# Retention values computed transposed for two heads at a time, with the context's block form built on the chip

**Profiler page.** How to read it: one execution, slowest core, us unless ns; L and a number is a source line. 1 busy time by engine, 2 the same in 40 slices (tenths; PEclk the granted TensorE clock), 3 DMA queues, 4 the chain that set the end, 5 groups by cost and what they waited for, 6 DMA issues and landing times. The chain is left out here.

```text
span 1132.8 us, 37502 instructions
## 1 busy us (share of the span) xinstructions
PE 956.0 (84%) x12758; PEld 747.6 (66%) x12759; DVE 811.2 (72%) x2243; ACT 570.9 (50%) x1229; POOL 651.1 (57%) x773
## 2 busy tenths in 40 slices
PE   3656789999999989999999988169999999999800
PEld 2444567777776767667767666158888888888700
DVE  4768677987777777777775553548887888888755
ACT  0322425555455444544555553156676666766535
POOL 0655546668787868858787442724444444444444
PEclk9778879999999999989999985579999999999955
DMA  8142212122222222211222200322121222222167
GB/s 260 26 107 51 54 29 42 47 58 59 60 56 66 51 49 67 61 43 47 58 50 57 58 22 18 77 54 61 56 63 56 58 57 60 58 58 58 38 221 231
DMA packets 154807, 76.58 MB, mean 68 GB/s; under 512 B 76096, under 2 KB 144064, under 8 KB 154688
## 3 DMA queue, kind: packets, MB, share of 16 engines
q1 hardware_dynamic: 134288, 44.86, 16.7%
q0 software_dynamic: 8704, 17.97, 4.8%
q10 hardware_dynamic: 11696, 12.08, 3.4%
HBM read 46.40 MB, written 28.48 MB: 66 GB/s over the span
## 5 line engine op out<-in xcount | busy, mean ns | idle before, releaser
L1504 POOL TENSOR_TENSOR prod_ev<-e_sb,q_v 128x512 f32<-128x512 f32 x256 | 292.7, 1173 | 89.5 <-ACT e_sb L859 89.5
L1559 POOL DMA_INDIRECT token_halves<-w_new,tok_i x144 | 140.2, 973 | 38.1 <-issue 30.9
L1097 DVE TENSOR_TENSOR prod_qk<-q_v,QKV 128x2048 f32<-128x2048 f32 x64 | 145.7, 2277 | 6.1 <-ACT q_v L851 6.1
L1528 POOL DMA_INDIRECT routed_rows<-xe,pos x128 | 127.7, 998 | 37.6 <-issue 37.6
L905 ACT ACTIVATE q<-XT,tab 128x256 f32<-128x256 f32 x256 | 97.0, 490 | 103.8 <-PE XT L623 103.8
L654 PE MATMUL ST<-ctx_bd,sm 128*64 128x16 f32 x2048 | 137.0, 213 | 3.6 <-issue 3.6
L654 PEld LDWEIGHTS ST<-ctx_bd,sm 128*64 128x64 f32 x2048 | 130.7, 144 | 9.1 <-issue 5.0
L1406 DVE TENSOR_TENSOR prod_ev<-prod_qk,prod_ev 128x1024 f16<-128x1024 f32 x72 | 88.2, 1225 | 55.7 <-ACT prod_ev L986 55.7
L995 ACT ACTIVATE prod_qk<-QKV,silu_scale 128x512 f32<-128x512 f32 x144 | 98.8, 687 | 57.2 <-PE QKV L759 56.3
L759 PE MATMUL QKV<-k_t,w_hl 128*128 128x256 f16 x864 | 118.5, 274 | 0.1
L759 PE MATMUL ST<-k_t,w_hl 128*128 128x256 f16 x864 | 118.4, 273 | 0.0
(11 more groups left out here) (159 smaller groups left out, 1859.5 us busy)
## 6 DMA issues: line engine op xcount, KB each, us to landing
w_new<-routed_rows SPq DMA_DIRECT2D x72, 130.0 KB
prod_ev<-token_halves SPq DMA_DIRECT2D x16, 512.0 KB, 4.9
x_sb<-x SPq DMA_DIRECT2D x32, 128.0 KB, 2.5
x_res<-x SPq DMA_DIRECT2D x128, 32.0 KB
head_rows<-o_n SPq DMA_DIRECT2D x32, 128.0 KB, 1.8
o_t<-head_rows SPq DMA_DIRECT2D x64, 64.0 KB
ctx_sb<-ctx SPq DMA_DIRECT2D x32, 128.0 KB, 2.4
ctx_bd<-ctx SPq DMA_DIRECT2D x64, 64.0 KB, 2.4
```

Source lines behind the costliest of these rows:

```text
L1097: eng.tensor_tensor(prod_qk[:, u, :, :].rearrange("p d (i j) -> p d i j", j=NH), q.unsqueeze(3).to_broadcast([P, HD, NH, NH]), k.unsqueeze ...
L1504: ins = eng.tensor_tensor(prod_ev[:, u, q, :, :, 0:HD], e_sb[:, it.slot(2), u, 64 * q:64 * q + 64].rearrange("p (i j) -> p j i", j=4).unsq ...
L1528: eng.indirect_dma_start(out=xs, out_offset=bass.IndirectOffsetOnAxis(ap=pos[:, r, 2 * u + k:2 * u + k + 1], axis=0), in_=xe[:, r, u, k, : ...
L1559: eng.indirect_dma_start(out=halves, out_offset=bass.IndirectOffsetOnAxis(ap=tok_i[:, s, u:u + 1], axis=0), in_=yw[:, s, u, :], in_offset= ...
```

**Timings so far.**

| | us |
|---|---|
| median of 3 runs | 1144.25 (1135.02 to 1151.54) |
| profiled execution, its own time | 1134.67 |
| its span in the profile | 1132.8 |
| TensorE busy (matmul) | 956.0 (84%) |
| TensorE busy (weight load) | 747.6 (66%) |
| DVE busy | 811.2 (72%) |
| GpSimd busy | 651.1 (57%) |
| ScalarE busy | 570.9 (50%) |

**Computes.**

```python
q = _xpos(split(Q, HEAD), downscale=False)
k = _xpos(split(K, HEAD), downscale=True)
v = split(V, HEAD)                       # Q = x after the first norm, K = V = ctx
D = _decay_mask(S, _gammas(HEADS))
scores = jnp.einsum('bhsd,bhtd->bhst', q, k) * D[None]
out = jnp.einsum('bhst,bhtd->bhsd', scores, v)
```

**Change tried.**

`ret_values` is turned round. The stationary operand is now a slice of `ctx_bd` for two heads (32 columns) and the moving one the masked scores of these two heads (128 columns). The result is transposed (feature by token, both heads' tokens against both heads' features), 16 matmuls per block, and lands in the second bank of `ST`. ScalarE copies this bank to `rt`, and `own_heads` multiplies `rt` as stationary operand with a constant selection matrix (8 matmuls of 64 columns), which turns it back and keeps each head's own part. ScalarE fills `ctx_bd` from `ctx_sb`, which was loaded already; the separate transfers and their ring of four buffers go, and two buffers stay. The order of the operations in a step, their lags, and the waits that follow from that order are new on TensorE, ScalarE, DVE and GpSimd.

```diff
+        **{f"head{n}": (p[:, None] // NH % 2 == n) & (p[:, None] // (2 * NH) == np.arange(S) // HD % 4)
+                       & (p[:, None] // HD % 2 == np.arange(S) // (4 * HD)) & (p[:, None] % HD == np.arange(S) % HD) for n in range(2)},
...
-    PE_LAGS, ACT_LAGS, DVE_LAGS, POOL_LAGS, SP_LAGS = 14, 13, 14, 11, 12
-    CTX_LAG, HEADS_LAG, BD_LAG = 9, 7, 11
+    PE_LAGS, ACT_LAGS, DVE_LAGS, POOL_LAGS, SP_LAGS = 13, 12, 14, 12, 9
+    CTX_LAG, HEADS_LAG = 9, 8
...
-        ctx_bd = sb("ctx_bd", [RING, 2, 2, P])
+        ctx_bd = sb("ctx_bd", [2, 2, NH, 2, HD])
+        rt = sb("rt", [2, 2, 2, S])
...
+                    wait(it, cb_ready, RING)
                     eng.dma_start(ctx_sb[:, r, :, :], ctx_duos[it.number()]).then_inc(ctx_in[r], 16)
-                if it := at(BD_LAG):
-
-                    r = it.slot(RING)
-                    wait(it, o_done[1], RING)
-                    for b in range(2):
-                        eng.dma_start(ctx_bd[S * b:S * b + S, r, :, b, :], ctx_rows[it.number()][b]).then_inc(bd_in[r], 16)
...
-            def ret_values(it, u):
-
-                wait(it, sm_ready[u])
-                if u == 0:
-                    wait(it, sm_ready[1])
-                    wait_ring(it, bd_in, per=32)
-                for h in range(NH):
-                    mm = eng.matmul(RET[S * u:S * u + S, :].rearrange("p (b c) -> p b c", b=2)[:, :, HD * h:HD * h + HD],
-                                    sm[:, u, h, :], ctx_bd[:, it.slot(RING), u, :, HD * h:HD * h + HD],
-                                    start=True, stop=True)
-                mm.then_inc(o_done[u], 1)
+            def ret_values(it):
+
+                wait(it, cb_ready)
+                wait(it, sm_ready[0])
+                wait(it, sm_ready[1])
+                for u in range(2):
+                    for q in range(2):
+                        for g in range(4):
+                            n = 2 * (4 * q + g)
+                            mm = eng.matmul(ST[QUARTER * g:QUARTER * g + QUARTER, 512 + P * (2 * q + u):512 + P * (2 * q + u) + P],
+                                            ctx_bd[:, it.slot(2), u, n:n + 2, :, :].rearrange("p h b d -> p (h b d)"),
+                                            sm[:, u, n:n + 2, :].rearrange("p h t -> p (h t)"), start=True, stop=True)
+                mm.then_inc(ov_done, 1)
+
+            def own_heads(it):
+
+                wait(it, rt_ready)
+                for h in range(2):
+                    for q in range(2):
+                        for u in range(2):
+                            mm = eng.matmul(RET[S * u:S * u + S, :].rearrange("p (b q g h d) -> p b q g h d", b=2, q=2, g=4, h=2)[:, :, q, :, h, :],
+                                            rt[:, q, u, h, :], const(f"head{h}"), start=True, stop=True)
+                mm.then_inc(o_done, 1)
...
+            def blocks(it):
+
+                wait_ring(it, ctx_in)
+                wait(it, ov_done, 2)
+                for b in range(2):
+                    ins = eng.copy(ctx_bd[S * b:S * b + S, it.slot(2), :, :, b, :],
+                                   ctx_sb[S * b:S * b + S, it.slot(RING), :, :].rearrange("p u (h d) -> p u h d", d=HD))
+                ins.then_inc(cb_ready, 1)
+
+            def ret_across(it):
+
+                wait(it, ov_done)
+                wait(it, o_done, 1)
+                eng.copy(rt[:, :, :, :, :].rearrange("p q u h t -> p (q u h t)"), ST[:, 512:1024]).then_inc(rt_ready, 1)
...
-                wait(it, o_done[u], 1)
+                wait(it, ov_done, 1)
                 eng.tensor_tensor(sm[:, u, :, :], ST[:, :].rearrange("p (h t) -> p h t", t=S),
```

More of the change, by code:

```diff
@@ L353, in build @@
         kt_done, qt_done = sem("kt_done"), sem("qt_done")
-        st_done, o_done, sm_ready = ([sem(f"{n}{u}") for u in range(2)] for n in ("st_done", "o_done", "sm_ready"))
+        st_done, sm_ready = ([sem(f"{n}{u}") for u in range(2)] for n in ("st_done", "sm_ready"))
+        ov_done, o_done, cb_ready, rt_ready = (sem(n) for n in ("ov_done", "o_done", "cb_ready", "rt_ready"))
         kt_ready, q8_ready = sem("kt_ready"), sem("q8_ready")
@@ L378, in build @@
         x_in, ctx_in, routed_out = (ring_sem(n) for n in ("x_in", "ctx_in", "routed_out"))
-        bd_in, y_in = (ring_sem(n) for n in ("bd_in", "y_in"))
+        y_in = ring_sem("y_in")
         chain, padi_ready, table_ready = sem("chain"), sem("padi_ready"), sem("table_ready")
@@ L569, in half_over @@
                 wait(it, own_ready)
-                wait_last(it, n_duo, (on_ready, 2), (rden_ready, 2), (cnt_ready, 12), (lg_ready, 10), (posf_ready, 12), (m_ready, 1), (two_ready, 1))
+                wait_last(it, n_duo, (on_ready, 3), (lg_ready, 10), (m_ready, 1), (cnt_ready, 12), (two_ready, 1), (rden_ready, 3), (posf_ready, 12))
                 eng.matmul(OVER, const("half_over"), m_own[:, :], start=True, stop=True).then_inc(half_done, 1)
@@ L583, in sums @@
                 if u == 0:
-                    wait_last(it, n_duo, (two_ready, -1), (on_ready, 1), (rden_ready, 1), (cnt_ready, 11), (lg_ready, 9), (posf_ready, 11), (m_ready, 0))
+                    wait_last(it, n_duo, (on_ready, 1), (lg_ready, 8), (m_ready, -1), (cnt_ready, 10), (two_ready, -1), (rden_ready, 1), (posf_ready, 10))
                 else:
-                    wait_last(it, n_duo, (posf_ready, 10), (m_ready, -1), (two_ready, -1), (on_ready, 1), (rden_ready, 1), (cnt_ready, 11), (lg_ready, 9))
+                    wait_last(it, n_duo, (on_ready, 1), (lg_ready, 8), (m_ready, -1), (cnt_ready, 10), (two_ready, -1), (rden_ready, 1), (posf_ready, 10))
                 for j in range(4):
@@ L595, in residual @@
                 wait_ring(it, y_in, per=96)
-                wait_last(it, n_duo, (res1_ready, 1), (x2t_ready, 6))
+                wait_last(it, n_duo, (res1_ready, 1), (x2t_ready, 5))
                 eng.matmul(Y, const("first"), bo_sb[:, :], start=True, stop=False, skip_group_check=True)
@@ L669, in gates @@
                 wait(it, x2t_ready)
-                wait_last(it, n_duo, (posf_ready, 2), (m_ready, -9), (two_ready, -9), (on_ready, -7), (rden_ready, -7), (cnt_ready, 3), (lg_ready, 1))
+                wait_last(it, n_duo, (on_ready, -6), (lg_ready, 1), (m_ready, -8), (cnt_ready, 3), (two_ready, -8), (rden_ready, -6), (posf_ready, 3))
                 for u in range(2):
@@ L679, in ranks @@
                 wait(it, cnt_ready, 1)
-                wait_last(it, n_duo, (two_ready, -11), (on_ready, -9), (rden_ready, -9), (cnt_ready, 1), (lg_ready, -1), (posf_ready, 1), (m_ready, -10))
+                wait_last(it, n_duo, (on_ready, -8), (lg_ready, -1), (m_ready, -10), (cnt_ready, 1), (two_ready, -10), (rden_ready, -8), (posf_ready, 1))
                 o = ohs[:, it.slot(2), :, :]
@@ L702, in step @@
                 spread_max(at)
-                if it := at(3):
-                    quarter_over(it)
+                if it := at(10):
+                    ret_values(it)
+                if it := at(2):
+                    scores(it, 0)
                 if it := at(9):
-                    keys_across(it)
+                    queries_across(it)
                 if it := at(4):
@@ L709, in step @@
                 if it := at(10):
[L710 to L716, removed]
+                    own_heads(it)
                 if it := at(0):
                     tokens_across(it)
[L719 to L722, removed]
+                if it := at(2):
+                    scores(it, 1)
+                if it := at(11):
+                    gates(it)
+                if it := at(2):
+                    half_over(it)
                 if it := at(4):
@@ L725, in step @@
                 if it := at(9):
-                    queries_across(it)
-                if it := at(2):
[L728 to L735, removed]
+                    before_ret_scores(it, 0)
+                if it := at(13):
+                    ranks(it)
+                if it := at(9):
+                    ret_scores(it, 0)
+                if it := at(8):
+                    keys_across(it)
+                if it := at(2):
+                    quarter_over(it)
+                if it := at(9):
+                    before_ret_scores(it, 1)
+                if it := at(0):
                     project(it)
                 if it := at(9):
[L738 to L742, removed]
+                    ret_scores(it, 1)
+                if it := at(6):
+                    residual(it)
+                if it := at(10):
+                    rows_across(it)
             run_steps(eng, n_duo, A_FIRST, PE_LAGS, step)
@@ L842, in tokens_across @@
                 wait(it, qkv_done, 2)
-                wait_last(it, n_duo, (qt_done, 9), (xt_done, 0), (kt_done, 9))
+                wait_last(it, n_duo, (xt_done, 0), (qt_done, 9), (kt_done, 9))
                 eng.copy(x_t[:, it.slot(2), :, :].rearrange("p u t -> p (u t)"), XKT).then_inc(xt_ready, 1)
@@ L875, in residual @@
                 wait(it, stat1_ready, 2)
```

(129 more changed lines are left out.)

24 lines of the change are left out of this document (3 added, 21 removed).

**Estimate beforehand.** TensorE was taken to bound the loop over blocks of 256 tokens; of about 1.9 us saved per block (60 us at most), 1.4 us were kept after waits, 45 us in all, giving 1099 us, range 1072 to 1138.

**Effect.** The kernel now needs 4.2% more time.

The changed kernel takes 1190.4 us (median of 10 runs, 1188.55 to 1192.19) against 1146.45 us of the kernel before in the same comparison: a ratio of 1.0415, 95% interval 1.0374 to 1.0457. It is slower. The profiled execution spans 1181.9 us against 1132.8.

The account below looks back on a forecast made before the run.

Parts of the forecast that it names:

- TensorE sets the pace of the loop, so what it saves lies on the path: Loop over blocks of 256 tokens: TensorE, busy 98 to 99% in steady stretches at about 19.3 us a block, sets the end.
- TensorE saves about 1.9 us a block, 60 us at most: Retention values on TensorE: 4.1 us per block removed, 1.15 and 1.05 us added; 32 times 1.9 = 60 us at most.
- ScalarE gains copies of 0.59 us and perhaps 0.8 us, and has room for them: ScalarE: a 512-column copy out of PSUM, 0.59 us, and two smaller, perhaps 0.8 us together; from 52% busy it has room.
- The new order of all the queues opens some waits, so of the 1.9 us a block 1.4 are left: All queues: GpSimd near 87%, DVE near 83% at 17.5 us per block, plus some waits, leave 1.4 us per block, 45 us.
- Half a burst of the old product: TensorE's selection: 16 records of 64-column weights with 64 columns, taken as half an old burst, so 1.05 us.
- The strongest way to a slower end: TensorE's wait for ScalarE's copy plus reshuffled order expose 2.6 us per block against 1.9 saved: about 1167 us; slower overall 0.06.

**Why the prediction was wrong.**

The forecast was a faster kernel, 1099 us with a range of 1072 to 1138, and 0.06 for slower. It measured 1190.4 us against 1146.45.

- **The main cause.** The change came with a new order of operations on all queues, and in that order two small vector operations that read two SBUF tensors each, the product `posw` and the norm shift, stand ahead of the first retention mask at the moment GpSimd starts a run of four products. The one that met the run was held to its end: in the changed kernel `posw` took 4.5 to 5.1 us in 13 of the 32 blocks and the norm shift 5.1 us in two more, where `posw` took at most 222 ns in the kernel before. The mask and TensorE's projection waited behind it, 5.16 us in a typical block. With these two operations moved ahead of the run, to the end of the preceding step of the same queue, and nothing else touched, the kernel took 1074.4 us instead of 1190.4.
- **TensorE sets the pace of the loop, so what it saves lies on the path.** Right for the order before: with the new operations in that order the kernel took 1069.2 us against 1147.8. It did not hold in the new order, where TensorE was idle a quarter of the time.
- **TensorE saves about 1.9 us a block, 60 us at most.** The term was too small. The new products of `ret_values` measured 1.08 us (estimate 1.15) and the selection in `own_heads` 0.69 us (estimate 1.05), so the saving is 4.08 - 1.77 = 2.3 us, times 32 blocks 74 us; 78.6 us were measured in the old order. Half a burst of the old product was a poor model for the selection.
- **ScalarE gains copies of 0.59 us and perhaps 0.8 us, and has room for them.** Right: the copy out of PSUM takes 0.59 us and the two block copies 0.82 us together, and in the old order no idle time stood ahead of the products that need the copy.
- **The new order of all the queues opens some waits, so of the 1.9 us a block 1.4 are left.** This is the step that failed. It charged a reordering of four queues with 0.5 us a block. It cost 121 us, 3.8 us a block. The reason given beside it was how busy GpSimd (87%) and DVE (83%) would become. In the old order these shares came about as forecast, 86% and 85%, without such a wait. What counts is not the shares but which vector operations come due while GpSimd multiplies. In the old order `posw` came while GpSimd was scattering; the diff puts it at the head of the DVE step, and moves GpSimd's products by a step. Both moves stand in the diff; that the two then meet was seen only in the trace after.
- **The strongest way to a slower end: TensorE waits for ScalarE's copy between its two products, and that and the new order expose 2.6 us a block, 1167 us.** The half on the order was right, and under-priced; the copy was not it.
- **The second price of a wait.** After the idle 5 us TensorE's granted clock was 0.50, its 1.2 GHz level, for nearly 5 us: projection 2.79 us and scores 1.99 us, where at clock 1.00, with the mask moved first, the same took 1.53 and 1.09. The forecast had no such term. In the changed kernel 17 of the 32 blocks show an idle stretch of 5.1 to 5.8 us (5.3 on average) with a projection of 2.79 us behind it: the 15 with a held operation, and two at the loop's jump (last section). With both operations moved ahead the wait was 0.4 us. An estimate from these rows is 17 times 7.1 us (4.9 of waiting and 2.2 of low clock), about 120 us: nearly all of the 121.

**What to carry to other kernels.**

Before pricing a reordering, list the vector operations with two SBUF inputs and GpSimd's runs on SBUF tensors, and see which now fall together and what stands behind them in the queue; an operation of 0.2 us there can stop a kernel whose every engine shows idle time. Issue such operations ahead of the run, or put the ones that others wait for in front. And when operations and order change together, try the operations in the old order first: here that gave 1069.2 us, and no kernel was faster.

**What the runs showed of the hardware.**

- A held vector operation waited out the whole run of four GpSimd products (4.51 us), not one of them (about 1.13 us). The Trainium skill, page "SBUF — State Buffer" (section "SBUF: two separate sides"), describes an exclusive lock on a port pair between GpSimd and a vector operation with two SBUF inputs, held for one instruction. The traces agree on who is held: the first mask and the maximum `m_sb`, which read one input in PSUM, ran on across such a run in their usual 1.22 and 0.28 us, and of the small operations with two SBUF inputs none that fell within a product ran at its free duration, in any of the nine traces. They do not agree on one instruction, since the hold spanned four; with the mask moved first `posw` came 0.47 us into the run and still ended with its last product. Whether GpSimd keeps the pair through the run or takes it anew each time the traces do not tell.
- Nor is it always four. In the kernel before, some blocks show such operations inside a longer run, with about one product's hold each, for example (start, length, engine, line):

```profile
409.88 3.77 POOL L1504 TENSOR_TENSOR prod_ev<-e_sb,q_v 128x512 f32<-128x512 f32 x3 [0.27 <-ACT e_sb L859]
409.92 1.40 DVE L1167 TENSOR_TENSOR xq_b<-x,tab 128x256 f32<-128x256 f32 x1
411.24 1.39 DVE L1154 TENSOR_TENSOR xk_b<-ctx_sb,tab 128x256 f32<-128x256 f32 x1
```

  They take 0.42 us when free. The length of the run does not decide it alone: with both operations moved ahead, `posw` of the first block still fell into a run of four and took only 0.91 us. What decides was not settled.
- In two blocks of the changed kernel DVE shows idle time called issue instead of a long operation: 4.93 and 4.84 us ahead of `posw`. The same two stand ahead of the mask when that was first (5.09 and 4.82 us), ahead of the norm shift when that was first (5.37 and 4.93 us), and ahead of `posw` with GpSimd's step in its old order (4.88 and 5.03 us). They are the steps at which the program's loop of four steps jumps back: at 430 us DVE's register instruction of the loop's line (L187) stands between idle pieces of 2.49 and 2.28 us. With both operations moved ahead no such idle time stands there. The idle time ends just behind GpSimd's products (0.13 us behind them at 435.6 us), but that the products cause it is not shown, so about 10 of the 121 us may have another cause.
